# Self-attention of a decoder layer: TensorE's own order of the pieces, and the pieces dealt anew over the slots

## The diff under test

PE, DVE and ACT each get an order of their own; PE's puts `p1` between the second and the third turn, and `p2` and `p3` ahead of `w0`. GpSimd follows PE's order, in which its own work stands as before. DVE's moves `w0` behind `p2` and `p3`. ACT's list is the old one. In the third slot the value projection `pr 4` moves to `p1`, the variance to `p2`, the output projection `wo 0` to `p3` and the normalising to `p4`. The shared PSUM banks are dealt round in PE's new order.

```diff
-        ORDER = "S m r p0 t0 t1 t2 e p1 w0 p2 p3 p4 p5".split()
+        ORDER = "S m r p0 t0 t1 p1 t2 e p2 p3 w0 p4 p5".split()
+        DVE_ORDER = "S m r p0 t0 t1 t2 e p1 p2 p3 w0 p4 p5".split()
+        ACT_ORDER = "S m r p0 t0 t1 t2 e p1 w0 p2 p3 p4 p5".split()
         PIECES = [[("qk", 1), ("pr", 0), ("pr", 1), None, None, None],
                   [("qk", 2), ("pr", 2), ("pr", 3), None, None, None],
-                  [("qk", 3), ("va", 0), ("pr", 4), ("no", 0), ("wo", 0), None],
+                  [("qk", 3), ("pr", 4), ("va", 0), ("wo", 0), ("no", 0), None],
                   [("qk", 0), ("wo", 1), ("pr", 5), None, ("xt", 0), ("xt", 1)]]
...
-        def walk(b, g, par, ahead, back, do):
+        def walk(order, b, g, par, ahead, back, do):
...
-            for o in ORDER:
+            for o in order:
...
-                walk(b, g, par, ahead, back, do)
+                walk(ORDER, b, g, par, ahead, back, do)
...
-                walk(b, g, par, ahead, back, do)
+                walk(ACT_ORDER, b, g, par, ahead, back, do)
...
-                walk(b, g, par, ahead, back, do)
+                walk(DVE_ORDER, b, g, par, ahead, back, do)
...
-                walk(b, g, par, ahead, back, do)
+                walk(ORDER, b, g, par, ahead, back, do)
```

## The computation

```python
x = x + attn(layernorm(x))            # x: (16, 224, 512)
...
qkv = x @ Wqkv.T                      # 16 heads of 32
q_rot, k_rot = rotate(q), rotate(k)
scores = q_rot @ k_rot.T / sqrt(32) - |i-j| / xi * gate      # causal
out = softmax(scores) @ v
return out @ Wo.T
```

## Baseline

| what | value |
|---|---|
| median of 3 runs | 3903.27 us (3901.8 to 3903.59) |
| profiled execution, its own time | 3898.35 us |
| its span | 3896.7 us |
| PE busy over the span | 3200.0 us (82%) |
| DVE busy | 2538.7 us (65%) |
| ACT busy | 1908.0 us (49%) |
| GpSimd (POOL) busy | 1301.8 us (33%) |
| PE busy from 300 to 400 us | 76.75 us of 100 |
| DVE busy from 300 to 400 us | 66.08 us of 100 |

### One profiled run, no edit

One profiled execution on the slowest core, in us unless ns is written; L12 is line 12 of the kernel. 1 busy time (PEld: TensorE's weight loads), 2 busy tenths in 40 slices (PEclk: granted clock), 3 DMA queues, 4 the chain that ended last, 5 costly groups with the idle time before them and its releaser, 6 DMA issues. The chain is left out here.

```text
span 3896.7 us, 58050 instructions
## 1 busy us (share of the span) xinstructions
PE 3200.0 (82%) x17440; PEld 2337.0 (60%) x17440; DVE 2538.7 (65%) x4417; ACT 1908.0 (49%) x4369; POOL 1301.8 (33%) x1166
## 2 busy tenths in 40 slices
PE   3777787786894999999999999999981999991499
PEld 2555565664673666666666666666651887870387
DVE  5666666675664666666666666666666665777853
ACT  2544444454443544444445445444443434776763
POOL 2222222222342555555555555555550110000000
PEclk9899999998996999999999999999995999995799
DMA  1000100001333111111111111111105455788874
GB/s 58 21 19 29 29 25 18 29 24 45 104 120 88 40 39 38 44 44 36 42 44 42 43 30 44 44 39 32 41 10 199 152 160 180 259 283 328 291 257 152
DMA packets 289061, 342.91 MB, mean 88 GB/s; under 512 B 137760, under 2 KB 162336, under 8 KB 287776
## 3 DMA queue, kind: packets, MB, share of 16 engines
q1 hardware_dynamic: 284608, 320.40, 26.2%
q0 software_dynamic: 4320, 20.97, 1.4%
HBM read 228.04 MB, written 113.25 MB: 88 GB/s over the span
## 5 line engine op out<-in xcount | busy, mean ns | idle before, releaser
L1541 POOL TENSOR_TENSOR b_summed<-b_summed,b_expo 125x448 f32<-125x448 f32 x512 | 606.1, 1184 | 389.8 <-ACT b_expo L1367 366.8
L1455 DVE TENSOR_REDUCE b_neg_max<-b_max 112x1 fp32r<-112x750 f32 x512 | 479.8, 937 | 384.6 <-PE b_max L1258 382.7
L1367 ACT ACTIVATE b_expo<-b_score 125x448 f32<-125x448 f32 x768 | 405.1, 542 | 523.9 <-PE b_score L1278 512.2
L1258 PE MATMUL b_max<-b_k_split,b_q_twice 128*112 128x512 f32 (+1 forms) x1024 | 299.8, 374 | 78.2 <-DVE b_neg_max L1455 77.8
L1292 PE MATMUL b_pv<-b_expo,b_v 125*64 125x224 f32 x3072 | 348.0, 362 | 0.0
L709 POOL TENSOR_TENSOR a_prob<-a_prob,a_inv_total 112x448 f32<-112x448 f32 (+1 forms) x128 | 164.7, 1308 | 477.5 <-DVE a_inv_total L659 477.5
L1278 PE MATMUL b_score<-b_q_twice,b_k_split 128*125 128x448 f32 x768 | 296.6, 386 | 28.6 <-ACT b_expo L1367 28.5
L1278 PE MATMUL b_score<-b_q_max,b_k_max 128*125 128x448 f32 x768 | 281.6, 367 | 0.0
L1258 PEld LDWEIGHTS b_max<-b_k_split,b_q_twice 128*112 128x112 f32 x1024 | 146.5, 176 | 222.3 <-DVE b_neg_max L1455 152.6
L1292 PEld LDWEIGHTS b_pv<-b_expo,b_v 125*64 125x64 f32 x3072 | 198.3, 136 | 114.8 <-issue 48.3
L67 PE MATMUL d_prod<-f_wd_high,f_d_ot_high 128*128 128x512 f32 x336 | 132.7, 395 | 140.4 <-DVE f_d_ot_low L2366 140.4
(11 more groups left out here) (303 smaller groups left out, 8613.8 us busy)
## 6 DMA issues: line engine op xcount, KB each, us to landing
b_q<-qn SPq DMA_DIRECT2D x512, 56.0 KB, 2.0
b_craw<-in_ctx_t_dram SPq DMA_DIRECT2D x96, 250.0 KB, 2.8
gate<-f_g_out SPq DMA_DIRECT2D x84, 256.0 KB, 2.0
f_g_in<-gate SPq DMA_DIRECT2D x42, 512.0 KB, 3.8
up<-f_g_out SPq DMA_DIRECT2D x84, 256.0 KB, 2.2
f_o_u<-up SPq DMA_DIRECT2D x42, 512.0 KB, 9.1
f_d_p<-gated SPq DMA_DIRECT2D x72, 256.0 KB, 4.4
f_d_u<-up SPq DMA_DIRECT2D x72, 256.0 KB, 4.7
```

The source lines that it names most:

```text
L1258: m = pe.matmul(max_bank[0:TQ, c0:c1], q_twice[:, h, q * TQ:(q + 1) * TQ], k_split[:, j, c0:c1], start=True, stop=True)
L1367: act.activation(expo[place(u, t)][:, :], score_bank[t % 2][0:CW, 0:2 * SEQ], ACT.Exp).then_inc(exp_done, 1)
L1455: dve.tensor_reduce(neg_max[:, s:s + 1], max_bank[0:TQ, 0:CTX], AX.X, ALU.max, negate=True).then_inc(max_done, 1)
L1541: pool.tensor_tensor(summed[u % 2][:, :], first_[:, :], second[:, :], ALU.add).then_inc(summed_done, 1)
```

## Expected

PE was taken to set the pace in self-attention. Its idle time falls from 91 to about 20 us in seven batches, 10 us a batch; 15 batches give 150, taken as 148, hence 3755 us, range 3715 to 3815 us.

## Measured

Run time went down by 4.7%.

The changed kernel takes 3716.35 us (median of 4 runs, 3714.68 to 3723.15); beside it the kernel before took 3902.53 us (3899.4 to 3903.59). The ratio is 0.9527, with a 95% interval of 0.9511 to 0.9544: 186.2 us less. That is 39 us under the 3755 us that were forecast. It lies in the range of 3715 to 3815 us by only 1.4 us, and one of the four runs (3714.68 us) lies outside it: that the range holds the median is in part luck.

A forecast was written before the change was run, and what follows sets the result against it.

The forecast's parts named there:

- PE sets the pace: Self-attention: PE, busy 76.75 us of 100 against DVE's 66.08, bounds it; its idle time there is almost wholly three waits.
- What a projection covers: Self-attention slots: a 2.75 us projection covers 1.6 us in every slot and 2.5 us in the third; 62.9 of 400 us go.
- DVE fits: Self-attention slots: DVE's 9.4 us of work nearly fills the new 11.7 us slot but fits; a little off for new waits.
- The loop's return: At each loop turn DVE's standstill stays; PE arrives 1.1 us later, some 5.8 us of wait remain, 20 of 400 us.
- The step that fell short: Self-attention sum: PE's idle time falls by 71 us in seven batches, 10 us a batch, 148 us over about 15 batches.
- The strongest way to a slower kernel: Self-attention: DVE, waiting for later third turns, delays its work over 1 us more in some 60 slots: 3960 us; slower, chance 0.03.

## Review

### Why the prediction was right, and where its sum fell short

**The main cause of the 186 us is that long projections now cover PE's waits for the copies of turned probabilities, and so keep its clock up behind them.** Over the whole span of the profiled executions PE's idle time fell from 696.7 to 553.0 us, 143.7 us less, and its busy time from 3200.0 to 3162.3 us, 37.7 us less, with the same 17440 matmuls.

**PE sets the pace, and its idle time is what the change removes: right.** Over self-attention PE's wait ahead of the third turn (`t2`) for ACT's copy fell from 99.1 to 6.5 us, and its waits ahead of the weighing (`w0`, the product of the turned probabilities with v) from 80.9 to 35.4 us. With the third turn put back behind the second, the changed kernel took 3809.8 us, 93.4 us more. With the weighing put back ahead of the long pieces it took 3863.0 us, 146.7 us more. The two parts don't add up to 186, since each needs the other: when only the third turn is covered, 1.6 us appear ahead of the weighing, 2.5 us in each fourth slot, and the clock falls again.

**What a projection covers: right.** The forecast took 1.64 us a slot out with a projection of 2.75 us. Ordinary slots went from 11.64 to 9.83 us, 1.81 us less; the distance between starts shows slightly more than the wait does. With the third slot's pieces dealt as before, so that only this slot had nothing between its turns, the kernel took 3749.5 us, 33.1 us more.

**DVE fits: right.** It was to have 9.4 us of work in a slot of 11.7 us, returns counted in, and new waits for a later third turn. In the stretch from 200 to 550 us a slot now takes 10.9 us with the returns and 9.8 us in most slots without; DVE is 82 to 86% busy and waits 0.9 us in 32 slots for the third turn. But DVE is now close. By this estimate of 9.4 us, a next step that takes much more off PE's slots needs less work on DVE too.

**The loop's return: the wait stays, as forecast, by a sum that is uneven.** The forecast said that PE comes to this wait 1.1 us later and has 5.8 us of it left. Over the five returns it went from 6.88 to 5.34 us in the mean, 1.5 us less. The forecast then took 20 us for what is left in the 400 us, which is three and a half returns, off waits of 28.1 us in which four were counted; for four its own 5.8 us make 23 us. The projection that before ran behind the wait at the lower clock is now done ahead of it, but the pieces that took its place run at the lower clock instead, so the clock gives about nothing back at the return.

**The step that fell short: the sum took PE's work as fixed and counted idle time alone.** It said that idle time falls by 71 us in seven batches, 10 us a batch, and 148 us in all, and it put what the clock gives back at nothing. Idle time fell by 143.7 us, nearly as forecast. The other 37.7 us are busy time, and most of them are the clock. Before the change PE ran at its lower level for 3 to 4 us behind the third slot's waits, once a batch. Summed from windows of 1 us, PE was busy at the lower level for 113 us of self-attention before (60 to 1000 us) and 55 us after (60 to 815 us); with 0.43 us a matmul there in place of 0.23, an estimate from these is 27 us saved. The direct proof is the kernel before with nothing moved and nine useless matmuls a batch put into the third slot's wait: 25.0 us faster than without them, with 58 us of busy time at the lower level. About 11 us are left. An estimate from the overlap at each removed wait (1.81 against 1.64 us a slot, 0.17 us for each of 58 waits) accounts for 10 of them; that part is argued and was not tried alone.

**The strongest way to a slower kernel** was that DVE, fed late, would hold the slots. DVE's 0.9 us of waiting for the third turn in 32 slots, and ordinary slots of 9.83 us that go back to 11.7 us when the third turn is put back, rule it out.

### What to carry to other kernels

Where an engine with an in-order queue waits for another's copy, put a long piece that needs nothing from it between the two, and follow the chain to the next wait: covering one wait without the next mostly moves it. Where the trace shows the 512-column matmuls behind a wait at 0.43 us from start to start and not 0.23, count that wait a second time: look at the distance between starts after each wait, not at the wait alone. To learn whether idle time costs clock, fill it with useless matmuls and move nothing else.

### What the runs showed of the hardware

The granted clock fell behind waits none of which was long. In the third slot of the kernel before PE waited 1.64 us, turned four tiles, waited 2.47 us, and then ran at the lower level; the first, second and fourth slots between the loop's returns, with 1.64 us of waiting alone, stayed at 1.00 from 200 to 600 us, also with the third turn put back. With the weighing put back ahead of the long pieces a single wait of 2.46 us was enough in each fourth slot of the loop, and in some third slots one of 1.63 us was, while others with the same wait stayed at 1.00. So the length of the wait alone doesn't decide it, and what does isn't shown. The Trainium skill (TensorE: Matmul & The Clock Gate, Part 1) says that a busy PE has 2.4 GHz and one that has been idle 1.2 GHz. The trace agrees as to the two levels, with 1.00 and 0.50.

Here the longer waits were followed by a longer stretch at the lower level. Windows of the kernel after behind the loop's return (PE alone):

```profile
304.00:310.00 6.00, 0.67 (x7) 0.94 0.00 0
310.00:316.00 6.00, 6.00 (x33) 0.50 0.00 0
316.00:322.00 6.00, 6.00 (x33) 0.99 0.00 0
```

PE was idle for 5.33 us and then worked without a break for six microseconds at 0.50. In the kernel before PE ran about as long at the lower level behind its return, from 370.6 to some 376.3 us.

DVE's standstill of 6 to 8 us at each return of the loop is there before and after (6.2 to 7.7 us before, 5.8 to 6.9 us after). No releaser is shown for it. The DMA view of the kernel before has two packets of the instruction queue in the standstill, from 357.1 to 364.1 us, and none in the 32 us from 366 to 398 us:

```profile
q14 instruction: 2, 0.02, 0.7%
```

It is the same at two other returns before and at two after. But the x of a later batch is loaded there too, and single packets of that queue pass elsewhere without a standstill. That DVE waits for instructions is suggested by this and not shown; it was not tried. It is the largest wait of PE that is left in this part.
